# Landmark products copied to SBUF whole, q and k stacks read in three transfers, one exponential moved to the end of the body

**Profiler page.** The page is one execution under the profiler, slowest core; times in us unless marked ns, Lnnn a source line. Parts: engine busy times, 40 slices in busy tenths (PEclk is TensorE's granted clock), DMA queues, the critical chain, the costliest instruction groups (busy, mean ns, idle before and its releaser), DMA issues.

```text
span 2691.3 us, 62609 instructions
## 1 busy us (share of the span) xinstructions
PE 2258.7 (84%) x23744; PEld 1712.7 (64%) x23744; DVE 1555.3 (58%) x4075; ACT 1432.5 (53%) x2457; POOL 392.8 (15%) x332
## 2 busy tenths in 40 slices
PE   2746888998889888988889888998889988888876
PEld 2635666776667666766667666676667766666654
DVE  4143577556765576556765576556665566665542
ACT  0021366556664566546664566555665565665554
POOL 0020022011210122111220122101220122100001
PEclk9856899999999999999999999999999999999888
DMA  3302433344334433344334433444334323333432
GB/s 97 88 1 61 129 92 95 98 137 135 101 107 122 141 102 91 113 130 136 98 100 140 126 103 97 121 121 134 96 109 136 105 81 112 109 113 109 120 106 62
DMA packets 189923, 287.41 MB, mean 107 GB/s; under 512 B 30232, under 2 KB 133720, under 8 KB 189256
## 3 DMA queue, kind: packets, MB, share of 16 engines
q1 hardware_dynamic: 189624, 283.33, 35.8%
HBM read 202.78 MB, written 80.44 MB: 105 GB/s over the span
## 4 chain that ended last, share of the span: by engine, by line
PE 55%; DVE 15%; ACT 9%; issue 8%; DMA 7%; SPq 5%; DVEq 1%; POOL 0%; ACTq 0%; POOLq 0%
PE pB L633 9%; PE pA L629 7%; PE pS L552 6%; PE pA L502 5%; PE pB L502 5%; PE pL L649 5%; DMA kd<-kh 4%; PE pL L677 4%; PE pA L507 3%; PE pC L587 3%; SPq L390 2%; DVE routed L1463 2%; DMA qs<-qd 2%; PE pS L574 2%; ACT pt L1031 2%
## 5 line engine op out<-in xcount | busy, mean ns | idle before, releaser
L1390 DVE TENSOR_REDUCE mx<-pS 70x4 f32<-70x280 f32 x1024 | 409.7, 440 | 210.9 <-PE pS L552 207.9
L1031 ACT ACTIVATE g<-pA,bf1c 128x280 f32<-128x280 f32 x512 | 246.2, 493 | 435.0 <-PE pA L629 434.2
L1031 ACT ACTIVATE pt<-pS,lncount 70x560 f32<-70x560 f32 x512 | 368.6, 720 | 183.5 <-PE pS L574 180.1
L633 PE MATMUL pB<-g,effn 128*128 128x280 f32 x1024 | 360.8, 445 | 4.1 <-ACT g L1031 2.7
L629 PE MATMUL pA<-y,effn 128*128 128x280 f32 x1024 | 326.9, 412 | 1.1 <-DVE y L1422 1.1
L1402 DVE COPY cxd<-pC 128x140 f32<-128x140 f32 x512 | 153.6, 300 | 289.5 <-PE pC L587 287.7
L552 PEld LDWEIGHTS pS<-ks,qs 127*70 127x70 f16 x4096 | 218.9, 118 | 118.4 <-DMA qs<-qd 43.5
L552 PE MATMUL pS<-ks,qs 127*70 127x70 f16 x4096 | 251.1, 204 | 49.9 <-DMA qs<-qd 38.6
L574 PE MATMUL pS<-qs,ks 128*70 128x140 f16 x2048 | 213.7, 226 | 41.8 <-ACT pt L1031 33.3
L574 PEld LDWEIGHTS pS<-qs,ks 128*70 128x70 f16 x2048 | 163.7, 112 | 120.2 <-ACT pt L1031 46.4
L587 PE MATMUL pC<-pt,vtok 128*32 128x70 f32 x8192 | 231.6, 231 | 0.9 <-ACT pt L1031 0.5
(11 more groups left out here) (196 smaller groups left out, 3872.4 us busy)
## 6 DMA issues: line engine op xcount, KB each, us to landing
patches<-x_in SPq DMA_DIRECT2D x48, 784.0 KB, 5.6
sumsd<-cxd SPq DMA_DIRECT2D x64, 560.0 KB, 3.0
effn<-effn_in SPq DMA_DIRECT2D x64, 514.0 KB, 3.8
ks<-kd SPq DMA_DIRECT2D x384, 70.0 KB, 2.5
qs<-qd SPq DMA_DIRECT2D x384, 70.0 KB, 2.5
kd<-kh SPq DMA_DIRECT2D x128, 140.0 KB, 4.4
qd<-qh SPq DMA_DIRECT2D x128, 140.0 KB, 4.3
cx<-sumsd SPq DMA_DIRECT2D x64, 280.0 KB
```

The source lines that it names most:

```text
L633: last = mm(pB[:, hf, 0:HC], ef(f, "w2", k * D, (k + 1) * D), halves(g[:, k, :])[:, hf], start=(k == 0), stop=(k == FCH - 1), skip_group_c ...
L1031: return nc.scalar.activation(out_, in_, f, **kw)
L1390: V.tensor_reduce(mx[:, b // 4, 4 * hf:4 * hf + 4, b % 4], pS[0:NT, hf, 0:HC].rearrange("p (h t) -> p h t", h=4), AX, ALU.max)\
```

**Starting point.**

| | us |
|---|---|
| median of 3 runs | 2685.85 (2681.43 to 2699.78) |
| the profiled execution | 2693.14, span 2691.3 |
| PE busy | 2258.7 (84%) |
| DVE busy | 1555.3 (58%) |
| ACT busy | 1432.5 (53%) |
| POOL busy | 392.8 (15%) |
| mean DMA rate | 107 GB/s |

**Reference program.**

```python
# landmark attention: best 4 of 64 segments of keys by centroid
route = jnp.einsum('bhnd,bhmd->bhnm', q, centroids) * scale
_, topk_idx = jax.lax.top_k(route, kl)                  # kl = 4
sel_k, sel_v = gather(k_seg, topk_idx), gather(v_seg, topk_idx)
attn = softmax(jnp.einsum('bhnd,bhnkd->bhnk', q, sel_k) * scale)
out = jnp.einsum('bhnk,bhnkd->bhnd', attn, sel_v)
# expert e of 8, on all tokens
q, k, v = split(x @ Wqkv.T + bqkv)
attn = softmax(jnp.einsum('bhqd,bhkd->bhqk', q * scale, k))
x = layernorm(x + (attn @ v) @ Wo.T + bo)
h = gelu(gelu(x @ W1.T + bf1) @ W2.T + bf2)
y = layernorm(x + h)
out = einsum('ebsd,bse->bsd', y, gated)                 # top 2 gates of 8
```

**Patch.** ScalarE copies every column of a part of the landmark products to `lms`, not only the scores; VectorE finds the eight best and marks them in that copy, in place, and `routed` is gone. TensorE waits for the copy alone before it refills pL. The DRAM buffers of the stacks hold each part as often as the stack does, in the order of the stack's rows, so k is written three times and q three times, and the reads are one transfer for k and two for q. On SyncE the stack is issued ahead of the attention weights' load, and the loads of feed-forward weights and gates around the two shifts. The exponential of the first image of a pair goes from tick 0 of the next body to tick 16 of its own, and its denominators from after the residual to tick 0. Two buffers are shared or shortened for room (`text_i`, `gate`).

```diff
-        routed = sb("routed", [128, RT, RW])
-        lms = sb("lms", [128, 2, RT, NTP])
+        lms = sb("lms", [128, 2, RT, LW])
...
-        qd = nc.dram_tensor("qd", (2, 2, 128, UC), F16, kind="Internal").ap()
-        kd = nc.dram_tensor("kd", (2, 2, 128, UC), F16, kind="Internal").ap()
+        qd = nc.dram_tensor("qd", (2, H // 2, 2, 3, DH, UC), F16, kind="Internal").ap()
+        kd = nc.dram_tensor("kd", (2, H // 2, 2, 3, DH, UC), F16, kind="Internal").ap()
...
                 def stack(e):
...
+                    kt = kd[par].rearrange("g a t d n -> t (g a) d n")
+                    qt = qd[par].rearrange("g a t d n -> t (g a) d n")
                     sp.wait_ge(k_high_ready, ready)
-                    sp.dma_start(kd[par, 0], kh16[:, 0, :]).then_inc(s_kd, 16)
+                    sp.dma_start(kt[0], kh16[:, 0, :]).then_inc(s_kd, 16)
+                    sp.dma_start(kt[1], kh16[:, 0, :]).then_inc(s_kd, 16)
+                    sp.wait_ge(k_low_ready, ready)
+                    sp.dma_start(kt[2], kh16[:, 1, :]).then_inc(s_kd, 16)
+                    sp.wait_ge(q_high_ready, ready)
+                    sp.dma_start(qt[0], qh16[:, 0, :]).then_inc(s_qd, 16)
+                    sp.dma_start(qt[2], qh16[:, 0, :]).then_inc(s_qd, 16)
                     at_least(sp, shifted_done, free)
-                    sp.wait_ge(k_low_ready, ready)
-                    sp.dma_start(kd[par, 1], kh16[:, 1, :]).then_inc(s_kd, 16)
-                    sp.wait_ge(q_high_ready, ready)
-                    sp.dma_start(qd[par, 0], qh16[:, 0, :]).then_inc(s_qd, 16)
                     sp.wait_ge(q_low_ready, ready)
-                    sp.dma_start(qd[par, 1], qh16[:, 1, :]).then_inc(s_qd, 16)
-                    kr = kd[par].rearrange("t (g a d) n -> t a d g n", g=H // 2, a=2)
-                    qr = qd[par].rearrange("t (g a d) n -> t a d g n", g=H // 2, a=2)
+                    sp.dma_start(qt[1], qh16[:, 1, :]).then_inc(s_qd, 16)
                     sp.wait_ge(s_kd, written)
-                    for a in range(2):
-                        for i, t in enumerate((0, 0, 1)):
-                            r = a * TERM + i * DH
-                            sp.dma_start(ks[r:r + DH, par, :, :], kr[t, a]).then_inc(s_stack[par], 16)
+                    sp.dma_start(ks[0:BAR, par, :, :], kd[par].rearrange("g a t d n -> (a t d) g n")).then_inc(s_stack[par], 16)
                     sp.wait_ge(s_qd, written)
                     for a in range(2):
-                        for i, t in enumerate((0, 1, 0)):
-                            r = a * TERM + i * DH
-                            sp.dma_start(qs[r:r + DH, par, a:H:2, :], qr[t, a]).then_inc(s_stack[par], 16)
+                        sp.dma_start(qs[a * TERM:(a + 1) * TERM, par, a:H:2, :], qd[par, :, a].rearrange("g t d n -> (t d) g n"))\
+                            .then_inc(s_stack[par], 16)
...
                 for e in bodies:
-                    load_att(e + 2)
                     if c.expert(e + 1):
                         stack(e + 1)
+                    load_att(e + 2)
...
                         sort_sums(e)
+                    if c.expert(e):
+                        load_effn(e)
                     if c.expert(e + 1):
-                        shift(e + 1)
+                        shift(e + 1, 0)
+                    if c.expert(e - 1):
+                        load_gates(e)
+                    if c.expert(e + 1):
+                        shift(e + 1, 1)
                     if e == 6 and c.unit(2):
                         load_later_patches(1)
-                    if c.expert(e):
-                        load_effn(e)
-                    if c.expert(e - 1):
-                        load_gates(e)
...
             def lm_products(c, b, part):
...
-                        pe.wait_ge(best_marked, c.by(2 * UB) + 2 * UB + 2 * b)
                         pe.wait_ge(lm_scores_kept, c.by(2 * UB) + 2 * UB + 2 * b)
...
-                    pe.wait_ge(best_marked, c.by(2 * UB) + 2 * UB + 2 * b + 1)
                     pe.wait_ge(lm_scores_kept, c.by(2 * UB) + 2 * UB + 2 * b + 1)
...
             def lm_keep_scores(c, b, part):
...
+                at_least(act, chosen_ready, c.by(UB) + UB + b - 1)
                 lo, hi = PARTS[part]
-                products = pL[0:RP, 0:(hi - lo) * LW].rearrange("p (j w) -> p j w", w=LW)
-                A(lms[0:RP, b % 2, lo:hi, :], products[:, :, 0:NTP], ACT.Copy).then_inc(lm_scores_kept, 1)
+                A(lms[0:RP, b % 2, lo:hi, :].rearrange("p j w -> p (j w)"), pL[0:RP, 0:(hi - lo) * LW], ACT.Copy).then_inc(lm_scores_kept, 1)
...
             # ScalarE's landmarks(c, e, t)
-                    if t == 0:
-                        lm_exp(c, 2 * a)
-                    elif t == 1:
+                    if t == 1:
                         lm_pen(c, 2 * a + 1)
...
                     elif t == 16:
+                        lm_exp(c, 2 * p)
                         lm_chosen_t(c, 2 * p + 1)
...
             # VectorE
-                    last = V.max(top8[0:RP, j, :], pL[0:RP, at:at + RW])
+                    last = V.max(top8[0:RP, j, :], lms[0:RP, b % 2, j, NTP:LW])
...
-                at_least(dve, chosen_ready, c.by(UB) + UB + b)
...
-                    last = V.match_replace(routed[0:RP, j, :], top8[0:RP, j, :], pL[0:RP, at:at + RW], -3e38)
+                    routes = lms[0:RP, b % 2, j, NTP:LW]
+                    last = V.match_replace(routes, top8[0:RP, j, :], routes, -3e38)
...
             # VectorE's landmarks(c, e, t)
                 if lm and a is not None:
-                    if t == 2:
+                    if t == 0:
+                        lm_denominators(c, 2 * a)
+                    elif t == 2:
                         lm_scores_of_chosen(c, 2 * a + 1)
...
                 if att:
                     sums(c, e, 1)
-                if c.unit(1) and after_pair(e) is not None:
-                    lm_denominators(c, 2 * after_pair(e))
```

More of the change, by code:

```diff
@@ L101, in build @@
         effn = [sb(f"effn{i}", [128, FW]) for i in range(2)]
-        text_i = sb("text_i", [128, B], I32)
         text_f = sb("text_f", [128, B])
@@ L140, in build @@
         acc = sb("acc", [128, UC])
-        gate = sb("gate", [RP, 6, RT, E])
+        gate = sb("gate", [RP, 4, RT, E])
         gate_s = sb("gate_s", [RP, 6, RT])
@@ L183, in build @@
         grow = [sb(f"grow{i}", [128, UC]) for i in range(2)]
-        qd = nc.dram_tensor("qd", (2, 2, 128, UC), F16, kind="Internal").ap()
-        kd = nc.dram_tensor("kd", (2, 2, 128, UC), F16, kind="Internal").ap()
+        text_i = grow[0][:, 0:B].bitcast(I32)
+        qd = nc.dram_tensor("qd", (2, H // 2, 2, 3, DH, UC), F16, kind="Internal").ap()
+        kd = nc.dram_tensor("kd", (2, H // 2, 2, 3, DH, UC), F16, kind="Internal").ap()
         shiftd = nc.dram_tensor("shiftd", (2, 2, H * UB // 2, NT), F16, kind="Internal").ap()
@@ L371, in stack @@
                     par = e % 2
-                    ready, free, written = c.by(E) + e + 1, c.by(64) + (e - 1) * 8, c.by(256) + (e + 1) * 32
+                    ready, free, written = c.by(E) + e + 1, c.by(64) + (e - 1) * 8, c.by(384) + (e + 1) * 48
                     if not c.static:
                         ready, free, written = sp.snap(ready), sp.snap(free), sp.snap(written)
+                    kt = kd[par].rearrange("g a t d n -> t (g a) d n")
+                    qt = qd[par].rearrange("g a t d n -> t (g a) d n")
@@ L391, in stack @@
                     sp.wait_ge(s_qd, written)
                     for a in range(2):
-                        for i, t in enumerate((0, 1, 0)):
-                            r = a * TERM + i * DH
-                            sp.dma_start(qs[r:r + DH, par, a:H:2, :], qr[t, a]).then_inc(s_stack[par], 16)
-                def shift(e):
+                        sp.dma_start(qs[a * TERM:(a + 1) * TERM, par, a:H:2, :], qd[par, :, a].rearrange("g t d n -> (t d) g n"))\
+                            .then_inc(s_stack[par], 16)
@@ L398, in shift @@
+                def shift(e, hf):
                     par = e % 2
-                    ready = [c.by(16) + e * 2 + hf + 1 for hf in range(2)]
-                    written = [c.by(256) + (e * 2 + hf + 1) * 16 for hf in range(2)]
+                    ready, written = c.by(16) + e * 2 + hf + 1, c.by(256) + (e * 2 + hf + 1) * 16
                     if not c.static:
[L402 to L408, removed]
+                        ready, written = sp.snap(ready), sp.snap(written)
+                    sp.wait_ge(shift_ready, ready)
+                    sp.dma_start(shiftd[par, hf], shift16[:, hf, :]).then_inc(s_shiftd, 16)
+                    sp.wait_ge(s_shiftd, written)
+                    sp.dma_start(qs[SHIFT:SHIFT + 1, par, :, hf * HC:(hf + 1) * HC],
+                                 shiftd[par, hf].rearrange("(h b) t -> h (b t)", h=H)[None]).then_inc(s_shift[hf], 16)
@@ L542, in maxima @@
                 if b == 0:
```

(24 more changed lines are left out.)

**Outcome.** Run time went down by 4.0%.

The changed kernel takes 2581.88 us (2578.28 to 2583.62) against 2687.68 us in the same comparison: ratio 0.9597, 95% interval 0.9569 to 0.9624, 105.8 us less.

A forecast was written before the change was run, and what follows sets the result against it. TensorE, busy 2258.7 of 2691.3 us, sets the end, so the change is worth what it takes from TensorE's waits. 55, 30 and 35 us saved less 10 us lost sum to 110, taken as 94 us: 2592 us, range 2550 to 2648.

The forecast's parts named there:

- The copy: Landmark products' PSUM bank, TensorE wait 71.5 us: free before VectorE begins, part returning as a wait for maxima; 55 us saved.
- The stack: TensorE's wait for the stacked q, 38.6 us, should nearly vanish as twelve reads become three; 30 us saved.
- the 3 us of the prediction: Stack transfers: some 3 us remain after extra copies and later-landing wide reads, more than the mean wait of 2.0 us.
- The feared case: Stack's wide reads spread badly over DMA engines, landing 2 us later per body: about 2725 us; slower by over 1% 0.04.
- The exponential of the landmark attention: At the body's end: normalised probabilities' wait, 26.2 us, should go, centred copy's, 24.0 us, shrink; 35 us saved.
- The 10 us to be lost ahead of the low part of k: VectorE: moved operations stand ahead of low k, where it waits 65.9 us in 64 bodies for ScalarE; 10 us lost.
- The sum: All terms on TensorE's waits: 110 us, taken as some 94 us, 3.5%, as waits that go uncover others.
- three operations moved away from ahead of it on VectorE: VectorE's queue ahead of the centred copy loses three operations, some 1.2 us, so TensorE's wait of 24.0 us shrinks.

**Why the prediction came out.**

**Main cause.** The kernel is 105.8 us faster (2687.68 to 2581.88), and the largest part is that the PSUM bank of the landmark products is free as soon as ScalarE has copied it, not after VectorE has marked the best routes in it. With this copy alone undone the changed kernel took 2633.92 us, 52 us more; with the copy alone the kernel before took 2643.67 us, 43 us less. TensorE's wait for the bank went from 71.5 to 7.2 us, and 22 us of that came back as a wait for the maxima, the row maxima that VectorE takes from TensorE's scores, since VectorE does the same marking in the same order.

**The copy, forecast at 55 us saved after a return on the maxima: right in mechanism, a little high in size.** It is 43 us alone, 52 us beside the other parts. The return is where the prediction put it, but 22 us in place of the 16.5 that its count leaves; not counted were the 12.1 us that the transposes of the chosen routes had waited for the marks. The larger copy has 417 columns, not the 423 of the prediction, and took 0.52 us against the 0.55 estimated.

**The stack, the high and low parts of q and k that are written to DRAM and read back, forecast at 30 us because twelve reads become three: the wait went as forecast, the reason was wrong.** The wait for the stacked q fell from 38.6 to 7.3 us. But with twelve narrow reads and two writes each of k and q put back into the changed kernel, and its new order of loads kept, the wait was 3.7 us and the time 2574.81 us, no worse than the changed kernel. With the three wide reads kept and the old order of loads put back, the wait was 39.5 us and the time 2604.11 us, 22 us worse. So what brought the stack in time is the order on the queue, which the prediction left out of its sum: before, the loads of feed-forward weights, gates and attention weights (987 KB) were issued right ahead of the stack's writes. In the body looked at, the first write was issued 1.7 us after its data were ready, and such writes landed 4.4 us after their issue; in the new order, with the same narrow transfers, that write was issued at once and the writes landed after 1.8 us. The Trainium skill, "DMA: Bandwidth & Descriptors", section "Queues, rings and completion order", says that a DMA engine consumes the descriptors of a ring in order; the trace agrees, 4.4 us behind 987 KB against 1.8 us without. In the old order the wide form did help: alone it gave the kernel before 20 us. There the last read of q was issued 1.4 us earlier (11.3 us in place of 12.7 after the high part of k was ready) but took 0.9 us longer to land (3.4 us against 2.5), so some 0.5 us remained, an estimate from these figures, not the 3 us of the prediction; in the new order the narrow reads are issued 3.5 us earlier. The feared case, wide reads that land the stack 2 us later in every body, did not come.

**The exponential of the landmark attention, moved to the body's end and forecast at 35 us: the waits shrank by that, but the time did not follow from it.** The waits for the normalised probabilities and the centred copy shrank by 38.6 us together in the changed kernel. With the exponential and the denominators moved alone they shrank by 38.2 us, yet the kernel took 2683.25 us, ratio 0.9985 with an interval up to 1.0003: the wait for the stacked q grew from 38.6 to 55.2 us and that for the transposed choice from 15.9 to 27.4 us. TensorE came to the stack 0.7 us a body earlier in the mean, and the stack's last read was issued only 0.3 us earlier. With the stack early the move should be worth more; 105.8 less 52 and 22 leaves 32 us, but the parts act on each other and the changed kernel was not run with the exponential put back, so that share is not shown.

**The 10 us to be lost ahead of the low part of k, because the denominators now stand before it on VectorE: missed.** TensorE's wait for it went from 14.0 to 11.9 us in the changed kernel, and grew by only 2.7 us with the exponential moved alone. VectorE's own wait for ScalarE ahead of that part shrank in that run from 65.9 to 45.0 us, so a good part of the moved work found room there.

**A cost that the prediction did not have.** The shift row, a row of the stack with a write and a read of its own, comes late: 23.9 us of wait, 17 times, against 1.2 us. SyncE's timeline of such a body in the changed kernel (start us, us, engine, line, transfer):

```profile
1041.23 0.46 SPq L409 DMA_DIRECT2D effn<-effn_in  x1
1044.45 0.34 SPq L401 DMA_DIRECT2D shiftd<-shift  x1
1049.39 0.64 SPq L403 DMA_DIRECT2D qs<-shiftd  x1
```

The 514 KB of feed-forward weights are issued 3.2 us ahead of a write of 4.4 KB, whose read can follow only 4.9 us later; with the old order of loads put back the write landed after 1.3 us in the median and the wait was 2.0 us. So the new order moves the congestion from the stack to the shift row, and saves more than it costs.

The sum, 110 us cut to some 94, came close to 105.8 in part by luck, because terms cancelled: the exponential and the wide reads do not give their terms by themselves, the order of loads and the 12.1 us of the transposes were not counted, the 10 us did not come, and neither the shift row (22.7 us more) nor the wait for the transposed choice (12.2 us more) was subtracted.

**What to carry to other kernels.**

Ask of a PSUM bank who holds it, not who works longest: a copy that is 0.14 us longer on ScalarE, busy for 53% of the span, freed it from 1.0 to 1.4 us of finding and marking on VectorE (the parts of one body of the kernel before). On one queue, place a large load that nobody needs soon behind the small transfers that somebody waits for, and look at what stands behind its new place too. A wait in the trace is worth its size only if the next thing on that path is ready: here 38.2 us of waits taken away ahead of a late stack left the time where it was.

**What was not expected of the hardware.**

A VectorE operation with two operands in SBUF was held up by GpSimd. In the kernel before, the masking of the second image's scores fell on the normalisation of the first and the next mask on GpSimd (timeline: start us, us, engine, line):

```profile
1307.36 1.18 POOL L1255 TENSOR_TENSOR probs<-probs,rden 112x355 f32<-112x355 f32 x1 [4.97 <-DVE rden L1487]
...
1308.03 2.13 DVE L1472 TENSOR_TENSOR probs<-pen,lms 112x355 f32<-112x355 f32 x1
1308.50 1.27 POOL L1261 TENSOR_TENSOR qxf<-const,qf 128x560 f32<-128x560 f32 x1
```

It took 2.13 us, ending 0.39 us after the second GpSimd operation, against a median of 0.53 us. It is so throughout: of the 64 maskings of the kernel before, the 21 that began during one GpSimd operation, with a second right behind it, took 2.13 us. The 7 that began during one without a second took 0.89 or 0.90 us, and the others 0.50 to 0.53 us, also the four during which a GpSimd operation began. In the changed kernel GpSimd has its part earlier, and the group's mean is 600 ns in place of 1088 ns, 31.2 us less of VectorE over 64 of them; it is the same with the exponential moved alone (601 ns). The Trainium skill, "SBUF — State Buffer", section "SBUF: two separate sides", tells of a port pair of VectorE and GpSimd that the one that starts first holds for its whole instruction, VectorE also when both its inputs are in SBUF and the GpSimd operation reads SBUF. The trace agrees with 2.13 us against 0.53 us.

The prediction had put the shorter wait for the centred copy down to three operations moved away from ahead of it on VectorE, some 1.2 us. But 22.0 of the 24.0 us of that wait fall in the 21 bodies with a masking of 2.13 us, 1.6 us over the median, which stands ahead of the centred copy too. No run moved the one without the other, so their shares are not shown.

The triple writes of k and q into a strided DRAM layout cost the queue more to issue: 0.56 to 0.61 us each in a body of the changed kernel against 0.32 to 0.49 us for the double writes, six in place of four, so that part of what the fewer reads save is spent again.
